# A 16-bit query mask row, turned with a 16-bit one, in an attention and experts kernel

**Profile.** One profiled execution on the slowest core, in us unless ns is written; L12 is line 12 of the kernel. 1 busy time (PEld: TensorE's weight loads), 2 busy tenths in 40 slices (PEclk: granted clock), 3 DMA queues, 4 the chain that ended last, 5 costly groups with the idle time before them and its releaser, 6 DMA issues.

```text
span 2175.8 us, 25110 instructions
## 1 busy us (share of the span) xinstructions
PE 1842.5 (85%) x7189; PEld 925.7 (43%) x7189; DVE 1421.0 (65%) x2516; ACT 745.3 (34%) x872; POOL 345.8 (16%) x371
## 2 busy tenths in 40 slices
PE   1549999999989999999899999999999999337774
PEld 0224444444544444444444444445444444313332
DVE  4866777776676767766777777666655563327775
ACT  0013333334433333344433333444343334113332
POOL 2600000000006000000050000000510000247776
PEclk9768999999999999999999999999999999568998
DMA  7010000100001001000000000000000000012230
GB/s 238 1 39 0 1 1 0 39 1 1 8 14 37 5 0 39 1 1 1 21 23 6 0 0 0 1 1 20 16 6 0 0 0 1 31 55 61 69 83 21
DMA packets 33164, 45.80 MB, mean 21 GB/s; under 512 B 19836, under 2 KB 21329, under 8 KB 31528
## 3 DMA queue, kind: packets, MB, share of 16 engines
q1 hardware_dynamic: 17796, 25.10, 4.2%
q0 software_dynamic: 10240, 8.80, 1.4%
q10 hardware_dynamic: 5028, 10.66, 1.3%
HBM read 20.91 MB, written 30.74 MB: 24 GB/s over the span
## 4 chain that ended last, share of the span: by engine, by line
PE 60%; DVE 24%; issue 9%; POOL 2%; ACT 2%; SPq 1%; DVEq 1%; DMA 1%; POOLq 0%; ACTq 0%
PE ps_o L658 17%; PE ps_a L574 12%; PE ps_s L754 8%; PE ps_s L755 8%; DVE mx L1184 6%; DVE h L1174 3%; PE ps_a L580 3%; PE ps_o L840 2%; PE ps_m L670 1%; PE ps_m L613 1%; PE ps_s L831 1%; PE ps_m L666 1%; POOL slots_x L495 1%; PE ps_a L820 1%; DVE ln_q L1088 1%
## 5 line engine op out<-in xcount | busy, mean ns | idle before, releaser
L948 ACT ACTIVATE p<-ps_s 128x1024 f32<-128x1024 f32 x512 | 523.7, 1023 | 999.6 <-PE ps_s L755 999.4
L1184 DVE TENSOR_REDUCE mx<-ps_a 128x1 f32<-128x512 f32 x1024 | 685.1, 688 | 241.3 <-PE ps_a L574 232.5
L658 PE MATMUL ps_o<-p,xs 128*64 128x512 f32 x2048 | 555.7, 622 | 0.0
L574 PE MATMUL ps_a<-kh,q 128*128 128x512 f32 x1024 | 439.0, 451 | 68.8 <-DVE mx L1184 49.9
L755 PE MATMUL ps_s<-q,kl 128*128 128x512 f32 x1024 | 405.8, 401 | 3.3
L754 PE MATMUL ps_s<-q,kh 128*128 128x512 f32 x960 | 404.2, 421 | 0.0
L574 PEld LDWEIGHTS ps_a<-kh,q 128*128 128x128 f32 x1024 | 185.0, 191 | 383.2 <-DVE mx L1184 294.3
L754 PEld LDWEIGHTS ps_s<-q,kh 128*128 128x128 f32 x960 | 182.6, 190 | 181.8 <-issue 98.3
L509 POOL COPY xw_now<-xw 128x780 f32 x16 | 13.4, 838 | 1375.1 <-DVE put_at L1288 1313.3
L755 PEld LDWEIGHTS ps_s<-q,kl 128*128 128x128 f32 x1024 | 193.1, 191 | 50.0 <-DVE q L1194 15.9
L658 PEld LDWEIGHTS ps_o<-p,xs 128*64 128x64 f32 x2048 | 102.0, 135 | 175.5 <-issue 165.8
(11 more groups left out here) (180 smaller groups left out, 1469.6 us busy)
## 6 DMA issues: line engine op xcount, KB each, us to landing
slots_x<-h ACTq DMA_DIRECT2D x16, 650.0 KB, 8.3
xhl<-slots_x SPq DMA_DIRECT2D x40, 260.0 KB, 2.7
xh<-in_x SPq DMA_DIRECT2D x8, 528.0 KB, 6.8
xc<-in_x SPq DMA_DIRECT2D x8, 512.0 KB, 8.5
out<-h SPq DMA_DIRECT2D x4, 1024.0 KB, 3.9
out<-p,add_at POOLq DMA_INDIRECT x160, 2.2
slots_x<-xw_now,put_now POOLq DMA_INDIRECT x96, 2.2
xs<-in_L_ffn_w SPq DMA_DIRECT2D x24, 64.0 KB
```

Of the source, the lines that this page charges most:

```text
L574: pe.matmul(ps_a[:, p % 2, :], q1[:, par, qt * P:(qt + 1) * P], kh[:, kc * 512:(kc + 1) * 512], start=True, stop=True).then_inc(a_full, 1)
L658: mm = pe.matmul(ps_o[D * i:D * (i + 1), :], xs[:, 2 * j + i, :], p32[:, j % R32, i * 512:(i + 1) * 512], start=(j == 0), stop=(j == STEPS ...
L948: act.activation(p32[:, j % R32, :], ps_s[:, 2 * (j % 2):2 * (j % 2) + 2, :], ACT.Exp, scale=SCALE).then_inc(p_ready, 1)
L1184: dve.tensor_reduce(mx[:, a % QT, a // QT:a // QT + 1], ps_a[:, p % 2, :], AX.X, ALU.max).then_inc(a_used, 1)
```

**Old kernel.**

| | before |
|---|---|
| median of 3 runs | 2177.31 us (2176.07 to 2177.32) |
| profiled execution | 2177.54 us, its span 2175.8 us |
| granted TensorE clock, mean | 0.941 |
| PE busy | 1842.5 us (85%), 7189 instructions |
| VectorE busy | 1421.0 us (65%), 2516 instructions |
| ScalarE busy | 745.3 us (34%) |
| GpSimd busy | 345.8 us (16%) |
| chain that ended last | PE 60%, DVE 24%, issue 9% |

**Reference program.**

```python
q = src @ Wq.T + bq
k = src @ Wk.T + bk
v = src @ Wv.T + bv
row_mask = (q[:, :, 0] != 0) & (k[:, :, 0] != 0)
mask = row_mask[:, :, None]
scores = jnp.einsum('bid,bjd->bij', q, k) * scale
scores = jnp.where(mask, scores, jnp.float32(-1000000000.0))
prob = jax.nn.softmax(scores, axis=-1)
prob = jnp.where(mask, prob, 0.0)
out = jnp.einsum('bij,bjd->bid', prob, v)
return out @ Wo.T + bo
```

**Change tried.**

`live` is held in float16 and the 1 that it is multiplied with is an element of a new float16 tile, written once at the start. The products, their number in the program and their places in `ps_m` (float32) are as before; `live` holds only 0 and 1.

```diff
         live_q = sb("live_q", [65, GQ])
-        live = sb("live", [65, 2, GQ])
+        live = sb("live", [65, 2, GQ], F16)
+        one16 = sb("one16", [65, 1], F16)
@@
                 for qt in range(QT):
                     mm = pe.matmul(ps_m[:, qt * (D + 2) + D + 1:(qt + 1) * (D + 2)], live[D:D + 1, par, qt * P:(qt + 1) * P],
-                                   ones[D:D + 1, 0:1], start=True, stop=True)
+                                   one16[D:D + 1, :], start=True, stop=True)
                 mm.then_inc(post_full, 1)
@@
             dve.memset(carry[:], 0.0)
+            dve.memset(one16[D:D + 1, :], 1.0)
             dve.memset(xh[:, 0:1, :], 0.0)
```

**Estimate beforehand.** The prediction took TensorE to bound the attention; 32 projections saving 0.46 us each give 14.7 us, less some 1 to 2 us for the maxima, so 2177.3 - 13.3 = 2164 us, with 2158 to 2171 us 8 times in 10.

**Outcome.** The edit saved 1.0% of the run time.

The changed kernel takes 2152.24 us (median of 6 runs, 2151.42 to 2159.4) against 2176.69 us for the kernel before (6 runs, 2172.0 to 2177.74): 24.45 us less. The ratio is 0.9898, with a 95% interval of 0.9882 to 0.9915, which is 18.5 to 25.7 us.

The account below looks back on a forecast made before the run.

Parts of the forecast that it names:

- The bound: Attention groups: TensorE sets the pace, busy 90% or more of nearly every slice from the fourth to the thirty-fourth of 40.
- the size of one 16-bit product: Live products of each projection: four one-pass 16-bit products take 0.59 us instead of 1.05, saving 0.46 us, 14.7 in all.
- the 13.3 us of the prediction: Whole kernel: net saving forecast, from 2177.3 us to 2164, after the deduction for the maxima.
- The row taken for one pass: Float32r products of the logits: four products, four records, 0.61 us, taken as the cost of one pass for 16-bit operands.
- The deduction of 1 to 2 us for the maxima: Attention: some 1 to 2 us taken off the saving for groups in which the maxima hold TensorE.
- The price of writing the row: VectorE instruction that writes `live`: still reads 32-bit numbers, so its 683 ns was kept.
- The way to the slower side: Projections: 16-bit passes stall TensorE or shift the ring, maxima waited for 0.6 us more each; 2182 us; slower over 0.2%: 0.03.

**Why the prediction was right in direction and half as large as the gain.**

**The bound was right.** The prediction said that TensorE sets the pace of the attention, so that what the live products (four in each of 32 projections, one projection a group of queries) give up comes off the end. They gave up 0.79 us a projection on the chain of waits, in which each piece of work is followed back to what released it (0.99 to 0.20 us for the four of them), 25.3 us in 32 projections, and the kernel became 24.45 us faster, 2176.69 to 2152.24. In the attention TensorE's busy time fell by 23.7 us and its idle time stayed, 94.7 us and 95.4. With eight 16-bit live products more in each projection, 0.19 us more on the chain, the stretch from the first projection to the last grew by 6.4 us, where 31 x 0.19 gives 5.9. Not parted by any run is TensorE's own time from VectorE's residual, the multiplication and addition behind the live products: both start earlier by what the products give up, and in the projection looked at TensorE waits 0.2 us for a maximum behind that residual in both kernels.

**The step that failed is the size of one 16-bit product.** A float32 live product shows in the trace as two weight loads and two matmuls, its two passes; a 16-bit one was expected to need one, and does. The prediction priced four of them as 3 x 0.115 + 0.245 = 0.59 us, with the spacing and the last record of 32-bit products; it counted the lost pass and gave the type no effect. They take 0.25 us: 3 x 0.03 + 0.158. With 0.25 in place of 0.59 the saving of a projection is 0.80 us and not 0.46, and the sum comes to 25.6 us and not 14.7.

**The main cause of the gain is that the live products take 0.20 us of each projection's chain and not 0.99, for two reasons of about the same size: one pass in place of two, and 16-bit operands.** With the live row in float32r, one pass of 32 bits, a projection's live products took 0.54 us on the chain: 0.45 us below the two passes of float32, 0.34 us above float16. From the first projection to the last this kernel took 1607.3 us, the one with float32 1618.3 and the one with float16 1594.8: 11.0 us come from one pass in place of two, 12.5 us from 16-bit operands, whose back-to-back products follow every 30 ns in place of every 115. The whole float32r kernel was 9.3 us faster than the float32 one beside it (5.7 to 12.8). That is less than the 13.3 us of the prediction, though its 0.46 us for the lost pass was right to 0.01 us in the trace. The row and the 1 that it is multiplied with changed type together; that it is the load of the row that became quicker, and not the product itself, is not shown.

**The row taken for one pass was a 32-bit row.** The prediction took its price from the logits products of the expert layer, four records in 0.61 us, right for one pass in 32 bits; the kernel with a float32r live row repeated it with 0.60 us. The logits products are float32r too, so they could not show what 16 bits do. No row of the kernel before had a 16-bit product, and the estimate should have had a second case for that. The Trainium skill, page "TensorE: Matmul & The Clock Gate", section "Weight-path perf modes — Fast Weight Load (FWL) and DoubleRow", has that case: a load of 128 weights is made fast unless its type is FP32, measured at about twice the speed. The trace agrees that the type matters: a load's record lasts 91 ns in float16, 187 in float32 and 186 in float32r, about twice; the spacing in a row of them falls further, to about a quarter.

**The width of 128 made no difference to the time, but to the load.** With each 16-bit product cut into two of 64 columns the records followed every 16 ns and the kernel took 2152.49 us, the same. The condition on 128 weights in that section therefore made no difference to this time. It is not refuted by it: a load of 64 16-bit columns lasted 106 ns and one of all 128 lasted 91, so the whole load is the quicker one for its columns. Why the halves keep up in spite of it is not known; with all low halves first, so that neighbours go to the same half of the output, they were still 18 ns apart.

**The deduction of 1 to 2 us for the maxima is neither shown nor refuted.** TensorE's wait for the maxima before the main products was 49.9 us and is 49.4, so it did not grow. VectorE's residual starts earlier by the same 0.8 us, so the two kept their distance, as argued. But the 31 distances between projections shrank by 23.5 us where 31 x 0.79 is 24.5, and single groups differ by more than that. **The price of writing the row was right**: 683 to 685 ns with a 32-bit or a 16-bit result. **The way to the slower side did not occur**: the next weight load and product (the weighting of the values) start 0.18 us after the first 16-bit product, with no wait between.

**Open:** what the 115 ns of a whole 32-bit load consist of. Cutting it into two of 64 columns in turn brought the records to 29 ns apart, with the low halves first to 46 ns; the order matters, which would fit loads that overlap where they go to different halves, but why two halves cost less than the whole was not found out. Also open is why single groups, most of them in the second half of the attention, are 1 to 2 us longer or shorter in one profile than in another; each kernel has one profile, and the kernel before alone ranges from 2172.0 to 2177.74 us. This hides differences of the whole kernel larger than a few us: the two orders of the float32 halves differ by 0.23 us a projection, 7.4 us in 32, and the kernels took 2168.53 and 2168.97 us, each beside its own kernel before (2176.84 and 2177.43).

**What to carry to other kernels.**

Where TensorE sets the pace, price a chain of tiny matmuls by the distance between records and not by the columns that move; count the passes and look at the type of the operands, and take the distance from a row of the same type, or give the price two cases when there is none. A row of flags that holds only 0 and 1 loses nothing in 16 bits and cost a quarter here: 1.05 to 0.25 us for four products. Where the operand must stay 32 bits, 64-column halves in turn are worth a trial: they gave 0.40 us a projection here, half of what float16 gave, and 8.3 us of the whole kernel, a third. Float32r in whole products gave about the same for this row of 0 and 1, 0.44 us a projection and 9.3 us. Read such small steps from the distances between like instructions, since whole-kernel times differed from them here by several us.

**What the runs showed of the hardware that was not expected.**

- Back-to-back matmul records with one or two moving columns and 128 stationary ones follow each other every 115 ns in float32 (one column, two records a product) and in float32r (two columns, one record), and every 24 to 30 ns in float16 (one column, one record).
- A load of 128 float16 columns lasts 91 ns and one of 64 lasts 106, though it loads half as much; in float32 they last 187 and 133.
- Two 32-bit products of 64 columns cost less than one of 128: for each pass 2 x 29 ns when the halves of the output alternate, 2 x 46 ns when the low ones come first, against 115. The Trainium skill, page "TensorE: Matmul & The Clock Gate", section "Architectural detail: the array is 16× 32×32, not 1× 128×128", says that a matmul can begin in one part of the array while others are still being loaded. The effect of the order agrees with that; no run here shows it to be the cause.
- In float16 the halves follow every 16 to 18 ns in either order, and a whole product every 24 to 30, so there halving gives and costs nothing.
- VectorE wrote the 1x512 row in the same 683 to 685 ns whether the result had 16 or 32 bits, from 32-bit inputs.
